# Experts' first layer: two halves of the outputs, with 64-row products in two row tiles

### Which function is being tuned?

```python
Xs = jnp.einsum('bmd,bmnp->bnpd', x, D)
hdn = _layernorm(Xs, ln_g[:, None, :], ln_b[:, None, :])
hdn = jnp.einsum('bnpd,ndh->bnph', hdn, w1) + b1[:, None, :]
hdn = jax.nn.gelu(hdn, approximate=False)
Ys = jnp.einsum('bnph,nhd->bnpd', hdn, w2) + b2[:, None, :]
Ys = Ys.reshape(bsz, n * p, d)
Y = jnp.einsum('bsd,bms->bmd', Ys, C)
```

### What does the change do?

The hidden layer of a group is written as two halves of 192 outputs, half 0 into bank 0 and half 1 into bank 1. For each half, 128 of the 192 input rows are a product of 128 rows (rows 64 to 191 for half 0, rows 0 to 127 for half 1), and the other 64 are a product of 64 rows, which lies in the upper row tile for half 0 and in the lower one for half 1. The bias becomes two products of 192 columns, and the second, into bank 1, waits until VectorE has copied the turned hidden layer out of that bank. Gelu reads both banks in one instruction. The host packs `w1` in chunks of 192 columns (the same bytes) and `p_ln` without zeros.

```diff
-    NG, _, W1C, HID = a["p_w1"].shape
+    NG, _, W1C, W1H = a["p_w1"].shape
+    HID = 2 * W1H
...
+        def hid_half(side):
+
+            return bank(side)[:, 0:W1H]
...
-                mm(bank(0)[:, 0:HID], pick[:, g % PB, :], bhl[:, 0:HID], start=True, stop=False, skip_group_check=True)
+                for side in range(2):
+                    if side and g >= 1:
+                        pe.wait_ge(m["hT_ready"], g)
+                    mm(hid_half(side), pick[:, g % PB, :], bhl[:, side * W1H:(side + 1) * W1H], start=True, stop=False,
+                       skip_group_check=True)
...
-                for half in range(2):
+
+                def slots(j, half, rows):
+                    return xsT[rows, half, place_of(g, j), :, :].rearrange("d b s -> d (b s)")
+
+                for j in range(GE):
+                    for side in range(2):
+                        rows = slice(side * DB, (side + 1) * DB)
+                        mm(hid_half(side)[32 * j:32 * j + 32, :], slots(j, side, rows),
+                           w1r[r][rows, 3 * j + 2, :], start=False, stop=False,
+                           tile_position=(side * DB, 32 * j), skip_group_check=True)
+                for side in range(2):
                     for j in range(GE):
-                        last = mm(bank(0)[32 * j:32 * j + 32, 0:HID],
-                                  xsT[:, half, place_of(g, j), :, :].rearrange("d b s -> d (b s)"),
-                                  w1r[r][:, 3 * (j // 2) + j % 2 + half, :], start=False, stop=(half == 1),
+                        last = mm(hid_half(side)[32 * j:32 * j + 32, :], slots(j, 1 - side, slice(0, P)),
+                                  w1r[r][:, 3 * j + side, :], start=False, stop=True,
                                   tile_position=(0, 32 * j), skip_group_check=True)
                 last.then_inc(m["hid_filled"], 1)
...
-                sc.activation(hs[:, g % 2, :], bank(0)[:, 0:HID], ACT.Gelu).then_inc(m["hid_gelu"], 1)
+                both = bass.AP(ps[:].tensor, ps[:].offset, ap=[list(ps[:].ap[0]), [512, 2], [1, W1H]])
+                sc.activation(hs[:, g % 2, :].rearrange("p (h c) -> p h c", h=2), both, ACT.Gelu).then_inc(m["hid_gelu"], 1)
```

More of the change, by code:

```diff
@@ L202, in build @@
         RING = 4
-        W1N, W2C = W1C * HID, GE * HC * D
+        W1N, W2C = W1C * W1H, GE * HC * D
         XN = 1 + P + 2 * DB
@@ L2091, in packed @@
     ne, d, hid = w1.shape
[L2092 to L2097, removed]
+    ng, h, c = ne // EXPERTS, d // 3, hid // 2
+    parts = [w1[:, h:, :c], w1[:, :2 * h, c:], np.concatenate([w1[:, :h, :c], w1[:, 2 * h:, c:]], axis=1)]
+    p_w1 = np.stack(parts, axis=2).reshape(ng, EXPERTS, 2 * h, 3, c).transpose(0, 2, 1, 3, 4).reshape(ng, 2 * h, -1, c)
     p_w2 = w2.reshape(ng, EXPERTS, P, hid // P, d).transpose(0, 2, 1, 3, 4)
     place = np.arange(ne).reshape(-1, 2, EXPERTS).transpose(0, 2, 1).reshape(-1)
[L2100 to L2105, removed]
+    p_ln = np.stack([ln_g[:, :2 * h].T, ln_g[:, h:].T, ln_b[:, :2 * h].T, ln_b[:, h:].T], axis=1)
     p_ln = p_ln[:, :, place]
```

### Where does the old version spend its time?

The page is one execution under the profiler, slowest core; times in us unless marked ns, Lnnn a source line. Parts: engine busy times, 40 slices in busy tenths (PEclk is TensorE's granted clock), DMA queues, the critical chain, the costliest instruction groups (busy, mean ns, idle before and its releaser), DMA issues.

```text
span 431.1 us, 8384 instructions
## 1 busy us (share of the span) xinstructions
PE 415.9 (96%) x3106; PEld 346.8 (80%) x3106; DVE 311.9 (72%) x794; ACT 237.6 (55%) x442; POOL 127.7 (30%) x211
## 2 busy tenths in 40 slices
PE   8899999999999999999999999999899999999995
PEld 5577766787899899888888888899765878778795
DVE  6799964885799888888889887687775445345364
ACT  4687744798445567744334857987765322323220
POOL 5886110764312933100023940033520000000000
PEclk9999999999999999999999999999999999999999
DMA  3226200201000000000000040009359999994005
GB/s 104 61 64 214 94 2 11 100 2 31 2 1 2 0 2 2 2 0 2 2 0 3 14 205 2 1 7 399 145 220 378 425 422 403 351 375 173 2 2 147
DMA packets 9880, 47.07 MB, mean 109 GB/s; under 512 B 1584, under 2 KB 4272, under 8 KB 5616
## 3 DMA queue, kind: packets, MB, share of 16 engines
q1 hardware_dynamic: 7584, 43.21, 26.2%
q0 software_dynamic: 864, 2.36, 1.8%
q10 hardware_dynamic: 1392, 0.96, 0.8%
HBM read 44.96 MB, written 1.57 MB: 108 GB/s over the span
## 4 chain that ended last, share of the span: by engine, by line
PE 85%; DVE 5%; ACT 3%; POOL 3%; issue 2%; DMA 0%; ACTq 0%; POOLq 0%; DVEq 0%
PE ps L1200 10%; PE ps L1037 8%; PE ps L1141 5%; PE ps L967 5%; PE ps L1170 4%; PE ps L1187 3%; PE ps L946 3%; PE ps L971 3%; PE ps L735 2%; PE ps L636 2%; PE ps L1017 2%; PE ps L1020 2%; PE ps L1019 2%; PE ps L1018 2%; PE ps L1021 2%
## 5 line engine op out<-in xcount | busy, mean ns | idle before, releaser
L2059 DVE TENSOR_TENSOR res<-ps,res 128x384 f32<-128x384 f32 x64 | 35.7, 558 | 29.2 <-PE ps L1200 24.1
L1200 PE MATMUL ps<-ys,ct 128*128 128x192 f32 x256 | 45.4, 331 | 0.0
L1200 PEld LDWEIGHTS ps<-ys,ct 128*128 128x128 f32 x256 | 41.2, 190 | 4.0 <-issue 3.7
L1539 ACT ACTIVATE hs<-ps 128x384 f32<-128x384 f32 x16 | 7.8, 490 | 61.1 <-PE ps L1141 61.1
L1423 ACT CAST et<-ps 128x512 fp32r<-128x512 f32 x32 | 17.2, 591 | 35.0 <-PE ps L946 35.0
L525 POOL TENSOR_SCALAR ve<-mv 128x1 f32<-128x1 f32 x32 | 10.7, 335 | 83.5 <-DVE mv L1889 53.4
L1415 ACT ACTIVATE zz<-zz,nmx 128x1024 f32<-128x1024 f32 x16 | 18.4, 1153 | 19.5 <-DVE nmx L1865 19.5
L1904 DVE CUSTOM_DVE_ANT_0 ec<-ps,zero 128x1024 f32<-128x1024 f32 x16 | 19.5, 1221 | 9.2 <-PE ps L1021 9.2
L967 PE MATMUL ps<-V,et 128*128 128x384 f32 x128 | 25.3, 339 | 0.4 <-ACT et L1423 0.4
L1872 DVE TENSOR_TENSOR etl<-ps,et 128x512 fp32r<-128x512 f32 x32 | 20.6, 686 | 6.2 <-ACT et L1423 6.1
L1141 PE MATMUL ps<-w1r,xsT 128*32 128x384 f32 x256 | 24.0, 492 | 0.0
(11 more groups left out here) (315 smaller groups left out, 1218.4 us busy)
## 6 DMA issues: line engine op xcount, KB each, us to landing
w1r<-in_p_w SPq DMA_DIRECT2D x16, 1152.0 KB, 10.1
w2r<-in_p_w SPq DMA_DIRECT2D x16, 1152.0 KB, 8.0
phT<-in_p_phi SPq DMA_DIRECT2D x1, 1024.0 KB, 4.8
wT<-in_p_qkv SPq DMA_DIRECT2D x1, 774.0 KB, 4.2
out<-res SPq DMA_DIRECT2D x3, 192.0 KB, 3.4
out<-res ACTq DMA_DIRECT2D x3, 192.0 KB, 3.8
wpn<-in_p_wpn SPq DMA_DIRECT2D x1, 516.0 KB, 3.9
wpT<-in_p_wp SPq DMA_DIRECT2D x1, 512.0 KB, 3.8
```

What stands on the lines that cost most here:

```text
L1200: last = mm(bank(5 + q % 3)[:, h * D:(h + 1) * D], ct[:, u % 2, k + h, :], ys[:, t % YR, b, :], start=True, stop=True)
L2059: v.tensor_tensor(res[:, i:i + 2, :], bank(5 + q % 3)[:, 0:2 * D].rearrange("p (h d) -> p h d", h=2), res[:, i:i + 2, :], ALU.add).then_in ...
```

### How fast was the old version?

| what | value |
|---|---|
| median of 3 runs | 434.41 us |
| the profiled execution, its own time | 432.95 us |
| its span | 431.1 us |
| PE busy | 415.9 us (96%) |
| DVE busy | 311.9 us (72%) |
| ACT busy | 237.6 us (55%) |
| mean granted clock of TensorE | 0.998 |
| first product of L1141 to the last | 316.2 to 407.3 us |

### Did it help?

Slower: a run takes 0.63% more time than it did.

| kernel | median | ratio to before, 95% interval |
|---|---|---|
| before | 433.27 us (431.42 to 434.52, 10 runs) | |
| changed | 436.32 us (434.81 to 438.64, 10 runs) | 1.0063 [1.0041, 1.0085] |

The change makes the kernel about 0.6% slower. The profiled execution took 438.64 us with a span of 436.8 us, and a mean granted clock of 0.991.

A forecast was written before the change was run, and what follows sets the result against it. TensorE, never idle from 324 us to the last group, sets the end there. First layer -5.2, tiling change +1.6, second bias +1.9, early waits +1.0 give -0.7 us, about 433.7, leaned to 433.2 us; range 429.5 to 438.0 us.

The forecast's parts named there:

- the price of this wait: First two groups: PE waits for VectorE's 0.55 us copy before the bias, about 0.5 us each, 1.0 us in all.
- the change of tiling: One more, between 64-row and 128-row products of the first layer: 0.1 us a group, 1.6 us in all; may hide.
- The 64-row products side by side in two row tiles: First layer: all eight tiles at once take 0.33 us, so the layer 0.98 instead of 1.31 us, 5.2 us less in 16.
- The second bias product: Before the first layer: second half and its weight load end about 0.12 us later per group, 1.9 us in all.
- The rival in the forecast: First layer: fp32 row tiles not side by side, layer again 1.31 us, about 439 us; slower by over 0.5%: chance 0.22.

### Why was the prediction wrong?

The forecast was 433.2 us, a range of 429.5 to 438.0, and most weight on no change or faster. The kernel got slower by 0.63% (interval 0.41 to 0.85%), 436.32 against 433.27 us. The forecast had started from 434.41 us, the median of three executions of the kernel before; ten gave 433.27 us, so 433.2 us was meant as a gain of 1.2 us.

**The main cause** is TensorE's new wait, in the second, third and fourth of the 16 groups of experts, for VectorE to copy the turned hidden layer out of the PSUM bank that the second half of the outputs now uses. With these three groups moved to banks that were free and all else of the change kept, the kernel took 431.8 us, against 434.8 us for the changed kernel at the same full clock: the waits cost 3.0 us. Put alone into the kernel before, the wait took it from 432.9 to 435.4 us at full clock; there it stands behind the whole bias product and not between two halves, and TensorE idled for 2.26 us instead of 2.63 us. The trace agrees piece by piece. From the first bias product of a group to whatever follows the second on TensorE, the changed kernel takes 1.50, 1.09 and 1.72 us in these groups, and with the other banks 0.37, 0.56 and 0.29 us. So the waits cost 1.13, 0.53 and 1.43 us, 3.1 us together.

**The step that failed: the price of this wait.** The forecast charged 0.5 us each in the first two groups that have it, 1.0 us in all: it took VectorE to be ready as soon as the hidden layer was turned, and took the third group to be covered by the turning of the combine weights, which stands between the turn and the bias from there on. Measured were 1.13, 0.53 and 1.43 us. One of the three was priced right, one at half, and the one charged with nothing cost most. What the forecast left out is the other work that VectorE has in front of the copy. The timeline of the third of these groups in the changed kernel:

```profile
331.64 0.61 PE L1172 MATMUL ps<-ident,hs 128*128 128x128 f32 x3
...
332.10 0.74 DVE L2068 SCALAR_TENSOR_TENSOR ys<-ps,halves,ys 128x192 f32<-128x192 f32 x2
...
332.75 1.40 DVE L2060 TENSOR_SCALAR ec<-ec,riC 128x1024 f32<-128x1024 f32 x2
...
334.07 0.55 DVE L2056 COPY hT<-ps 128x384 f32<-128x384 f32 x1
```

The turn ends at 332.25, but the copy begins at 334.07, behind an update of `ys` and 1.40 us of normalising `ec`. The kernel before shows the same lag, harmless there because nothing on TensorE needed the copy until the second layer. Its rows for the first and the third of these groups:

```profile
318.70 0.42 PE L1133 MATMUL ps<-bhl,pick 128*128 128x384 f32 x1
...
319.25 0.51 DVE L2037 COPY hT<-ps 128x384 f32<-128x384 f32 x1
...
328.12 0.42 PE L1133 MATMUL ps<-bhl,pick 128*128 128x384 f32 x1
...
329.05 0.55 DVE L2037 COPY hT<-ps 128x384 f32<-128x384 f32 x1
```

The copy ends at 319.76, 1.06 us after the bias product has begun, and at 329.60, 1.48 us after it. These are within 0.1 us of what the waits cost there, 1.13 and 1.43 us, so the price stood in the profile of the kernel before. The forecast had read VectorE's copy in one group in steady state only, where it ends 0.1 us after the bias begins.

**The sum.** With the other banks the rest of the change gained 1.1 us at full clock (431.8 against 432.9 us) where the forecast had 1.7 us, and the waits cost 3.0 us where it had 1.0 us. That makes 1.9 us slower in place of 0.7 us faster. The forecast leaned another 0.5 us to the gain, because the change of tiling might hide behind products in flight; it cost more than forecast, as follows.

**The 64-row products side by side in two row tiles**: right in kind. Made as products of 128 rows in the four column tiles, the same products took 0.67 us instead of 0.49 us. The forecast had 0.33 us for them and 0.1 us for the change of tiling, 0.43 us; if the products themselves take the 0.33 us, the measured 0.49 us makes that change worth about 0.16 us, an estimate from these figures. The rows show a gap there: the sixteen loads of the 64-row tiles are done in 0.18 us, and then no weights are loaded for 0.30 us until the 128-row products begin. Without row tiles the loads of the first sixteen products end at 411.06 and the next begin at 411.09. The Trainium skill says in TensorEngine Tiling (Array Packing), section Tiling Modes, that changing the tiling mode drains TensorE; the trace agrees, with the gap of 0.30 us at the change and none without it. The whole layer went from 1.31 to 1.16 us, a saving of 0.15 us where the forecast, with the change of tiling taken off, had 0.23 us.

**The second bias product**: 0.12 us forecast per group, 0.10 us measured in steady state. Together a group gained 0.05 us where the forecast had 0.11 us. Over the 11 intervals from the fifth group to the last this is 0.5 us.

**The rival in the forecast** (row tiles that do not run side by side, 439 us) named the wrong danger: they do, and the kernel still got slower.

**The clock** was no part of the forecast. At full clock the changed kernel is 1.9 us slower (434.8 against 432.9 us); the medians lie 3.05 us apart. The rest goes with the clock: 11 of 16 executions of the changed kernel had a mean granted clock of 0.995 or less, six of them near 0.990 with 437.7 to 438.6 us, while 12 of 30 of the kernel before were at 0.994 or 0.995 and none below. Both profiles of the changed kernel are of its low kind: in the second, the granted clock was 0.79 between 308 and 316 us and 0.57 between 322 and 326 us. In both, 28 matmul instructions in front of the changed code took 6.52 us where they take 4.84 us in the kernel before, so the first drop cost 1.7 us; in the first, the stretch from the first bias product to the first layer of the fifth group took 21.16 us where it took 16.58 us with the other banks, and less the 3.1 us of the waits this leaves about 1.5 us for the second drop (an estimate). The first drop is in front of the changed code. What brings the second is open: it follows the first wait, but no run of the eight with the wait alone in the kernel before, nor of the four with halves and waits but no row tiles, was below 0.993, and none of twelve with row tiles and no waits was below 0.996. These are few executions, and whether the second drop needs the first is not shown either.

The forecast did not question the second bank. The Trainium skill says in TensorEngine Tiling (Array Packing), section Restrictions and Gotchas, that different row tiles cannot access the same PSUM bank simultaneously; no run here tried that. But nothing tied the second half to the bank with the late copy in these groups, as the kernel with other banks, at 431.8 us, shows.

### What carries over to other kernels?

When an operation starts to share a buffer with another, read in the trace when that buffer comes free in every stage, the first rounds above all, and not in one round of steady state: the gain of 0.05 us per group was real, and three early groups took 3 us away. A lag of an engine that waits for nobody is invisible until something waits for it; its rows (here a copy that ends 1.5 us after the product that would now need it) stand in the profile of the kernel before. And a split like this one, which takes a quarter off the rounds of the first layer, also doubles its instructions (16 to 32), adds a bias product and adds a change of tiling; of 0.33 us gained in the layer on paper, 0.05 us per group were left.

### What did the runs show of the hardware?

In fp32, sixteen instructions of 64 rows and 192 columns in eight tiles (two of rows times four of columns) took 0.49 us, and sixteen of 128 rows in four tiles 0.67 us. So the eight tiles did run more than four at a time, but with the change of tiling behind them they took 0.73 of the time and not half.

The granted clock of TensorE fell to 0.50 at some time between 309 and 313 us behind short idle times (0.93 and 1.16 us, with 0.92 us of products between them) in both profiled executions of the changed kernel, and stayed at 1.00 behind the same idle times in the profile of the kernel before and in those of the other three kernels. It also differs between executions of one kernel: 12 of 30 of the kernel before had a lower mean clock and took 1.7 us longer. Where in them the clock fell is not known, as none of them was profiled.
